# Keys padded by GpSimd, whole stacks loaded once, and maxima over 128 rows in units of two heads

### What is the reference?

```python
# layer 0; layer 2 is the same without the mask, with biases on q and k
qkv = (x @ Wqkv).reshape(b, t, 3, H, hd).transpose(2, 0, 3, 1, 4)
q, k, v = (qkv[0], qkv[1], qkv[2])
scores = jnp.einsum('bhqd,bhkd->bhqk', q, k) * hd ** (-0.5)
scores = jnp.where(causal, scores, -jnp.inf)
attn = jax.nn.softmax(scores, axis=-1)
out = jnp.einsum('bhqk,bhkd->bhqd', attn, v)
out = out.transpose(0, 2, 1, 3).reshape(b, t, c)
return out @ Wproj + bproj
```

### What does the change do?

Group 0 gets its stacks straight from a projection with replicated weights. The other groups are loaded from DRAM in four batches into buffers that hold all eight groups, with a fourth block of rows (zero for queries, 64 at the head's row for keys). GpSimd makes the four masked key copies. Maxima use all 128 rows; the loop goes by units of two heads with eight maxima each, and the turn adds the negated maxima, times 1/64, to the turned queries, in two quarters of 32 rows. Causal scores are taken in three batches instead of four halves. The loops are unrolled. In layer 3 the weight split stands ahead of the first maxima, the key projection uses another bank, and the turned maxima fill 128 rows.

```diff
+        q_st = sb("q_st", [P, NGRP, T], F16)
+        k_st = sb("k_st", [P, NGRP, T], F16)
+        k_pad = sb("k_pad", [P, 2, GH, T], F16)
...
+            def pe_direct(self, pe):
+                for i in range(2):
+                    nc.tensor.matmul(ps[:, i, :], w_rep[:, self.n, i, :, :, :].rearrange("p j q d -> p (j q d)"), xm[:, 0, :],
+                                     start=True, stop=True).then_inc(self.dir_ps.sem, 1)
...
-                last = nc.tensor.matmul(dst, q_max[:, s, t * P:(t + 1) * P], k_head[0:96, s, j, 0:seen[t]],
-                                        start=True, stop=not causal)
+                last = nc.tensor.matmul(dst, q_st[:, i, t * P:(t + 1) * P], k_pad[:, i % 2, j, 0:self.seen[t]],
+                                        start=True, stop=not self.causal)
...
+            def pe_turn(self, pe, u):
+                i, p = divmod(u, 2)
+                half = slice(2 * VW * p, 2 * VW * (p + 1))
+                pe.wait_ge(*self.max_taken.at(8 * u + 8))
+                if u:
+                    pe.wait_ge(*self.max_in.at(u))
+                nc.tensor.matmul(ps[half, 6, :], ident16[:, half], q_st[:, i, :], start=True, stop=False)
                 for t in range(KT):
-                    last = nc.tensor.transpose(ps[0:VW, 6, t * P:(t + 1) * P], neg_max[:, s, t, :], ident[:, :])
+                    last = nc.tensor.matmul(ps[half, 6, t * P:(t + 1) * P], neg_max[:, u % 2, t, :], ident_max[:, :],
+                                            start=False, stop=(t == KT - 1))
...
+            def pe_unit(self, pe, u):
+                maxima(0)
+                maxima(1)
+                self.pe_turn(pe, u)
+                maxima(2)
+                maxima(3)
+                values(0)
+                self.pe_scores(pe, u, 0)
+                self.pe_scores(pe, u, 1)
+                maxima(4)
+                maxima(5)
+                values(1)
+                self.pe_scores(pe, u, 2)
+                maxima(6)
+                maxima(7)
+                if self.ne == 4:
+                    self.pe_scores(pe, u, 3)
...
-            def dve_keys(dve, i, s, uses, j, reuse):
-                if j == 0:
-                    dve.wait_ge(loaded[s], uses * 32 + 64)
-                if reuse:
-                    dve.wait_ge(score_ps, i * 8 - 16 + 2 * j + 2)
-                nc.vector.tensor_scalar(k_head[:, s, j, :], k_stack[:, s, :], headmask[:, j:j + 1], None,
-                                        ALU.mult).then_inc(k_made, 1)
...
+            def pool(self, pool):
+                pool.wait_ge(const_made, 1)
+                if self.layer == 0:
+                    pool.wait_ge(w_bulk, 16 * len(weights))
+                    replicate_pool(1, w_qkv2[:, 0, 0:GH * DH], w_qkv2[:, 1, 0:GH * DH])
+                for i in range(NGRP):
...
+                    if i >= 2:
+                        pool.wait_ge(*self.exp_done.at(2 * self.ne * (i - 1)))
+                    for j in range(GH):
+                        last = nc.gpsimd.tensor_scalar(k_pad[:, i % 2, j, :], k_st[:, i, :], headmask[:, j:j + 1], None, ALU.mult)
+                        if j % 2:
+                            last.then_inc(self.k_made.sem, 1)
...
+            def sp(self, sp):
+                sp.wait_ge(pad_stored, 16 * 8)
+                self.proj.sp_store(sp, 0)
+                self.proj.wait_stored(sp, 0)
+                load(0, 0, 1, 2)
+                load(1, 0, 2, NG)
+                self.proj.sp_store(sp, 1)
+                self.proj.wait_stored(sp, 1)
+                load(2, 1, 0, 1)
+                load(3, 1, 1, NG)
...
         def dve3_body(dve, u):
+            if u % NB == 0 and project:
+                dve3_weights(dve, u // NB + 1)
             if ahead:
                 dve3_maxima(dve, u + 1, 0)
             if u:
                 dve3_sum_lo(dve, u - 1)
-            if u % NB == 0 and project:
-                dve3_weights(dve, u // NB + 1)
```

More of the change, by code:

```diff
@@ L156, in build_program @@
         w_hi = late[:, VRING * T:].bitcast(F16)[:, 0:3 * P].rearrange("p (s n) -> p s n", s=3)
[L157 removed]
+        w_lo = sb("w_lo", [P, 3, P], F16)
         amax = sb("amax", [NB * VW, 2])
[L159 removed]
+        neg_max3 = sb("neg_max3", [P, 2, KT, 2, DW], BF16)
         ps = ctx.enter_context(nc.psum_tensor("ps", [P, 8, T], F32))
[L163 removed]
+        stacked = {layer: nc.dram_tensor(f"stacked{layer}", (2, NB, H, 4, DH, T), F16, kind="Internal").ap()
                    for layer in (0, 2)}
@@ L231, in setup_sp, with replicate_pool @@
                 sp.dma_start(temp[VW * b:VW * b + H, :], a["L1_cond_temperature"].rearrange("a b h -> h (a b)")).then_inc(rows_rest, 16)
+            sp.wait_ge(pad_made, 2)
+            for layer in (0, 2):
+                for b in range(NB):
+                    for i in range(2):
+                        sp.dma_start(stacked[layer][i, b, :, 3, :, :], pad_rows[:, i, :]).then_inc(pad_stored, 16)
+        def replicate_pool(layer, wq, wk):
+            for i, w in enumerate((wq, wk)):
+                for part in range(3):
+                    nc.gpsimd.tensor_copy(w_rep[:, layer, i, :, part, :],
+                                          w.rearrange("p (j d) -> p j d", d=DH)).then_inc(rep_made, 1)
         def setup_pool(pool):
@@ L542, in dve, with __init__, at @@
                         behind(dve, b)
+        class Line:
+            def __init__(self, sem, base):
+                self.sem, self.base = sem, base
+            def at(self, n):
+                return self.sem, self.base + n
+        dir_sems = [sem("dir_ps"), sem("dir_hi"), sem("dir_ready")]
+        qk_sems = [sem("qk_ps"), sem("hi_ready"), sem("lo_ready")]
+        v_sems = [sem("v_ps"), sem("v_ready")]
+        stored_sems = [sem(f"stored{b}") for b in range(NB)]
+        loaded_sems = [sem(f"loaded{n}") for n in range(4)]
+        group_sems = [sem("v_made"), sem("pv_done"), sem("out_free")]
+        max_sems = [sem("max_ps"), sem("max_taken")]
+        turn_sems = [sem("max_turned"), sem("max_in"), sem("k_made")]
+        exp_sems = [sem("score_ps"), sem("exp_done")]
         class Projections:
@@ L548, in __init__ @@
                 self.layer, self.norm, self.w, self.bias = layer, norm, (wq, wk, wv), (bq, bk)
[L549 to L588, removed]
@@ new lines, in pe_keys, with pe_values @@
+            def pe_keys(self, pe, b, i):
+                pe.wait_ge(ln_out, self.norm.count(b))
+                nc.tensor.matmul(ps[:, self.qk_bank[b][i], :], self.w[i], xm[:, b, :], start=True, stop=True).then_inc(self.qk_ps.sem, 1)
+            def pe_values(self, pe, b):
+                for k in range(KT):
+                    last = nc.tensor.matmul(ps[:, self.v_bank[b], k * P:(k + 1) * P], xm[:, b, k * P:(k + 1) * P], self.w[2],
+                                            start=True, stop=True)
+                last.then_inc(self.v_ps.sem, 1)
@@ new lines, in act_direct, with act @@
+            def act_direct(self, act):
+                act.wait_ge(rep_ready, 6)
+                if self.n:
+                    act.wait_ge(mods_done, 6)
+                for i in range(2):
+                    act.wait_ge(*self.dir_ps.at(i + 1))
+                    nc.scalar.activation(split0[:, i, :], ps[:, i, :], ACT.Identity, scale=part_col[:, i:i + 1],
+                                         bias=rep_cb[:, self.n, i:i + 1]).then_inc(self.dir_hi.sem, 1)
+            def act(self, act, b):
+                for i, hi in enumerate((q_hi, k_hi)):
+                    act.wait_ge(*self.qk_ps.at(2 * b + i + 1))
+                    nc.scalar.activation(hi[:, b, :], ps[:, self.qk_bank[b][i], :], ACT.Identity,
+                                         bias=self.bias[i]).then_inc(self.hi_ready.sem, 1)
+                act.wait_ge(*self.v_ps.at(b + 1))
+                nc.scalar.copy(v_all[:, b, :, :, :].rearrange("p g k n -> p k g n"),
+                               ps[:, self.v_bank[b], :].rearrange("p (k g n) -> p k g n", k=KT, g=NG)).then_inc(self.v_ready.sem, 1)
@@ new lines, in sp_store @@
+            def sp_store(self, sp, b):
+                for i, parts in enumerate(((q_hi, q_lo, q_hi), (k_hi, k_hi, k_lo))):
+                    sp.wait_ge(*self.hi_ready.at(2 * b + i + 1))
+                    sp.wait_ge(*self.lo_ready.at(2 * b + i + 1))
+                    for part, tile in enumerate(parts):
+                        sp.dma_start(stacked[self.layer][i, b, :, part, :, :], tile[:, b, :]).then_inc(self.stored[b].sem, 16)
+            def wait_stored(self, sp, b):
+                sp.wait_ge(*self.stored[b].at(16 * 6))
@@ L750, in act_output @@
-            def act_output(act, i):
-                act.wait_ge(pv_done, i + 3)
-                nc.scalar.copy(att_out[:, i, :], ps[:, 7, :]).then_inc(out_free, 1)
-            def sp_load_max(sp, i, s):
-                for dst, kind, rows in ((k_stack[0:96, s, :], 1, 96), (q_max[:, s, :], 0, 96)):
```

(163 more changed lines are left out.)

456 lines of the change are left out of this document (190 added, 266 removed).

### What did one profiled run look like?

One profiled execution on the slowest core, in us unless ns is written; L12 is line 12 of the kernel. 1 busy time (PEld: TensorE's weight loads), 2 busy tenths in 40 slices (PEclk: granted clock), 3 DMA queues, 4 the chain that ended last, 5 costly groups with the idle time before them and its releaser, 6 DMA issues.

```text
span 636.4 us, 8767 instructions
## 1 busy us (share of the span) xinstructions
PE 561.4 (88%) x3112; PEld 208.4 (33%) x3112; DVE 377.2 (59%) x613; ACT 329.5 (52%) x447; POOL 157.7 (25%) x115
## 2 busy tenths in 40 slices
PE   5888989989997779999997949988989898899997
PEld 3544444423342222222222322322323232332233
DVE  6575766324543788788802174777776876765120
ACT  3245555654415246666673635646556565566234
POOL 9200000210000000000110204546554465554400
PEclk9789999999998879999998987989999999999999
DMA  6721000000000220000000000000000000000001
GB/s 204 221 79 38 19 21 23 2 0 1 0 0 1 80 69 21 30 24 19 19 1 12 1 0 13 1 12 6 10 12 1 13 1 13 0 2 1 0 2 33
DMA packets 16148, 16.00 MB, mean 25 GB/s; under 512 B 1747, under 2 KB 14852, under 8 KB 16116
## 3 DMA queue, kind: packets, MB, share of 16 engines
q1 hardware_dynamic: 13508, 10.26, 5.1%
q0 software_dynamic: 1120, 3.61, 1.9%
q10 hardware_dynamic: 1488, 1.70, 0.8%
HBM read 10.91 MB, written 3.67 MB: 23 GB/s over the span
## 4 chain that ended last, share of the span: by engine, by line
PE 61%; DVE 19%; DMA 9%; ACT 4%; SPq 4%; issue 2%; DVEq 0%; ACTq 0%
DMA q_max<-split 8%; PE ps L1173 8%; DVE neg_max L1308 6%; PE ps L679 5%; PE ps L1159 5%; DVE neg_max L732 4%; PE ps L666 4%; PE ps L640 4%; PE ps L1099 4%; PE ps L501 3%; PE ps L1132 3%; DVE k_stack L1286 2%; PE ps L1219 2%; PE ps L496 2%; PE ps L974 2%
## 5 line engine op out<-in xcount | busy, mean ns | idle before, releaser
L732 DVE TENSOR_REDUCE neg_max<-ps 128x1 f32<-128x512 f32 (+3 forms) x256 | 137.0, 583 | 20.5 <-PE ps L643 12.6
L748 ACT ACTIVATE big<-ps 128x1024 f32<-128x1024 f32 (+2 forms) x128 | 107.0, 864 | 66.0 <-PE ps L669 34.8
L640 PE MATMUL ps<-k_head,q_max 96*128 96x512 f16 (+3 forms) x256 | 86.0, 369 | 22.3 <-DVE neg_max L732 12.0
L1308 DVE TENSOR_REDUCE neg_max<-ps 128x2 bf16<-128x1024 f32 x64 | 78.3, 1228 | 44.0 <-PE ps L1132 44.0
L1249 ACT ACTIVATE big<-ps 128x1024 f32<-128x1024 f32 x64 | 65.4, 1022 | 56.2 <-PE ps L1162 56.2
L1349 POOL TENSOR_TENSOR hid<-hid,big 128x1024 f32<-128x1024 f32 x32 | 76.0, 2374 | 14.4 <-ACT big L1249 11.0
L798 POOL COPY v_pad<-v_all 128x128 f32 (+1 forms) x16 | 4.6, 292 | 264.1 <-PE ps L679 191.1
L666 PE MATMUL ps<-q_exp,k_head 128*128 128x512 f16 (+3 forms) x256 | 68.9, 347 | 0.7 <-ACT big L748 0.5
L1173 PE MATMUL ps<-big,w_ada 128*64 128x512 f32 x256 | 68.9, 617 | 0.0
L1349 POOL TENSOR_TENSOR hid<-big 128x1024 f32<-128x1024 f32 x16 | 40.4, 2523 | 102.5 <-ACT big L1249 102.5
L679 PE MATMUL ps<-big,v_pad 128*32 128x512 f32 (+3 forms) x512 | 56.7, 523 | 0.3 <-ACT big L748 0.3
(11 more groups left out here) (206 smaller groups left out, 874.8 us busy)
## 6 DMA issues: line engine op xcount, KB each, us to landing
w_pair<-in_L_cond_W_qkv SPq DMA_DIRECT2D x8, 192.0 KB, 2.8
q_exp<-split SPq DMA_DIRECT2D x14, 96.0 KB
k_stack<-split SPq DMA_DIRECT2D x12, 96.0 KB
q_max<-split SPq DMA_DIRECT2D x12, 96.0 KB
split<-q_hi SPq DMA_DIRECT2D x8, 128.0 KB, 1.8
split<-k_hi SPq DMA_DIRECT2D x8, 128.0 KB, 1.8
w_up<-in_L_cond_W POOLq DMA_DIRECT2D x3, 256.0 KB, 4.5
w_down<-in_L_cond_W POOLq DMA_DIRECT2D x3, 256.0 KB, 5.4
```

The costliest lines, as they stand in the source:

```text
L640: last = nc.tensor.matmul(dst, q_max[:, s, t * P:(t + 1) * P], k_head[0:96, s, j, 0:seen[t]], start=True, stop=not causal)
L732: nc.vector.tensor_reduce(neg_max[:, s, t, DH * j:DH * j + 1], ps[:, max_bank(n, first), 0:seen[t]], AX_X, ALU.max, negate=True).then_inc( ...
L748: nc.scalar.activation(probs[:, s, j, at:at + n], src, ACT.Exp, scale=scale).then_inc(exp_done, 1)
L1308: nc.vector.tensor_reduce(neg_max3[:, u % 2, t, :, 0], ps[:, bank:bank + 2, :], AX_X, ALU.max, negate=True).then_inc(max3_taken, 1)
```

### How long did it take before?

| | before |
|---|---|
| median of 3 runs (lowest, highest) | 636.05 us (635.77, 641.82) |
| the profiled execution, its own time | 638.58 us |
| its span in the profile | 636.4 us |
| TensorE busy (share of the span) | 561.4 us (88%) |
| VectorE busy | 377.2 us (59%) |
| ScalarE busy | 329.5 us (52%) |
| GpSimd busy | 157.7 us (25%) |
| chain that ended last: TensorE, VectorE, DMA | 61%, 19%, 9% |

### What happened to the run time?

Run time went up by 0.92%.

The changed kernel takes 640.62 us (median of 20 runs, 636.79 to 645.60), the kernel before beside it 635.38 us (20 runs): a ratio of 1.0092 with a 95% interval of 1.0067 to 1.0117. It is slower by about 1%; 616 us, between 600 and 633, was forecast.

A forecast was written before the change was run, and what follows sets the result against it. The prediction took TensorE's work, about 11.8 us a group in layer 2, as the bound, the rest waiting for maxima. Gains of 7 us (layer 2), 8 (causal layer) and 5 (weight split) made 20 us: likeliest 616 us, between 600 and 633.

The forecast's parts named there:

- That a group takes 10.7 us in layer 0 and 12.4 us in layer 2: Attention loops: a four-head group falls from 11.7 to 10.7 us (8 us in all) and from 13.3 to 12.4 (7 us).
- That the late padding at the start cancels against starting on half a group: Layer starts: half-group start gains about 2 us a layer; padding awaiting every weight and the second group's late load cancel it.
- That GpSimd's copies fit: Attention loops: GpSimd makes four key copies at about 1562 ns each, some 6.3 us a group, within the period.
- The strongest way to the other side: GpSimd key copies at 3 us each: four take 12 us a group, above the causal layer's period; about 645 us.
- That the moved weight split gives 5 us: Last attention: the 2.72 us split, moved ahead of two maxima, hides partly: 0.7 us seven times, about 5 us.

### Why was the prediction wrong?

The change came out 1% slower (640.62 us, ratio 1.0092) where 20 us less were forecast. The main cause is that the first layer lost 22.3 us, by a late start and a slower loop, which ate the 20.2 us that the last attention gained; the third layer's attention, where 7 us were expected, gave nothing clear of the spread between traces (1.7 us in the pair compared).

In the loops of layers 0 and 2 TensorE computes row maxima (VectorE reduces each), a turn that puts the reduced maxima into the rows of the queries, scores, and value steps that need ScalarE's exponentials.

- **That a group takes 10.7 us in layer 0 and 12.4 us in layer 2.** This is the step that failed most. The sum took TensorE's own work (11.8 us in layer 2), 0.3 us for a second turn, and little else, so it assumed that the waits for maxima go when the loads go. The loads did leave the chain (9% of DMA became 1%), but the waits stayed: the periods rose from 11.57 and 13.15 to 12.51 and 14.24 us. One part is the second turn, which costs 0.67 us a group in layer 0 and 0.56 us in layer 2 by start times, about twice what was written down. What is left (0.27 and 0.53 us), and the waits that the old loop had too, lie in the order: TensorE must have the last reductions ahead of each turn, and six reductions are called for in a row around it (3.68 us of VectorE's work), while VectorE idles elsewhere (90.9 us in all ahead of these reductions, the start included). With only the first value step put ahead of the third and fourth maxima the periods fell to 12.30 and 13.63 us; with all maxima early in the unit layer 0's fell to 10.66 us, about the forecast, with both turns still there. For layer 2 no order that was run came below 13.63 us, and all maxima early gave 14.55 us; there the value step of every second unit then waited for the last exponential of ScalarE (1.19 us in the unit looked at) and the row of reductions came behind it. That the order moves the period is shown; whether an order or a looser wait brings layer 2 below its period before stays open. A smaller slip: 11.7 us was taken for the old period of layer 0, where the row named for it shows 12.00 us and six groups average 11.57.
- **That the late padding at the start cancels against starting on half a group.** This step failed for layer 0. GpSimd waited 8.70 us for the last weight load before it padded the first group, and the first maxima ran at 36.63 us instead of 27.28. With that wait moved behind two groups they ran at 27.17 us and the kernel took 632.8 us, about 8 us less. Even then the first value step came at 50.67 us, not before the 46.79 of the old kernel, so starting on half a group gained nothing here. Projections of the second batch entry and small weight matmuls, which had run ahead of the loop before, now stand among its first maxima and units; no run took them out. In all the first value step came 13.5 us later than before (60.32 against 46.79; 9.5 to 13.5 us over the traces with the same code). In layer 2, with no such wait, it came 9.4 us earlier, counted from the up-projections of layer 0 (89.76 against 99.16), but other traces with the same code there put this gain between 2.4 and 9.4 us. TensorE's granted clock has a share in it, how large was not taken apart: before, it was 0.50 (the level of 1.2 GHz) for 13.6 us of that start, behind a wait of 2.81 us for the first keys and with maxima held up by reductions; in the trace after it stayed at 1.00, though not in every trace of that code (0.68 from 236.5 to 247.0 us in the run with key copies of 8 columns). So the two did not cancel, and the weight wait alone was several times the 2 us written down.
- **That GpSimd's copies fit.** This held: 1561 ns a copy against the 1562 ns taken, 6.47 us a group. The strongest way to the other side, copies so slow that they set the loop, was not what happened. With copies of 8 columns instead of 512, which took GpSimd from 6.47 to 1.44 us a group, the periods stayed at 12.51 and 14.24 us. Nor did the copies slow VectorE: its reductions took 587 ns on average, 583 before. The Trainium skill, page "SBUF — State Buffer", section "Who interferes with whom", says that a reduction never contends with GpSimd; the trace agrees.
- **That the moved weight split gives 5 us.** That it gains was right; the term was too small by a factor of two to three, and the reason was another. The term took the split as 2.72 us of work, of which 0.7 us for every two units would be hidden. But 2.72 us was the time beside a running sum of GpSimd, and in the new place the same operation takes 0.55 us. The kernel before with only this move took 624.99 us (ratio 0.982), 11 to 12 us less, and two units 25.42 us instead of 27.1; the changed kernel without it took 656.08 us, 15 us more. Already before, the shortest of the eight splits took 548 ns, against a median of 2716; the prediction read the long one as the operation's cost. The same section of the Trainium skill says that a VectorE instruction with two SBUF inputs, as the split is, contends with a GpSimd instruction that reads SBUF, and that the order of issue decides which of them blocks; the trace agrees, as the split started 0.22 us behind the sum that it met and ended 0.42 us behind that sum's end.
- **The rest of layer 3's gain.** From the kernel before with only the split moved to the changed kernel, two units fell by another 0.97 us, from 25.42 to 24.45 us. The key projection's own bank and the maxima's matmul over 64 rows instead of 32 stand there; they were not run one by one.

Taken apart by the two traces, the change is: start of layer 0 +13.5 us, its loop +5.6 us (0.94 us six times), its end +3.2 us (the cause stays open), layer 2 -1.7 us, layer 3 -20.2 us, together +0.4 us of the 0.5 us between the two spans. The medians differ by 5.2 us, as the execution profiled before lay 3.2 us above its kernel's median and the one after 1.9 us below.

### What carries over to other kernels?

When a load or an engine leaves the critical chain, write down the next wait in the new order of instructions before booking the gain: the work of the busiest engine is only a lower bound, and an extra hand-over between engines (here the second turn, 0.56 to 0.67 us a group) is paid in every round. When a preparation for a later stage is put ahead of other work on an engine, that work waits too (8.70 us here), so look at what stands behind it. Before a difference of a few microseconds between two traces is given a cause, look whether a second trace of the same code shows it. And when an operation has a minimum far below its median (548 against 2716 ns), find out what ran beside it before taking either as its cost.

### What did the runs show of the hardware?

A VectorE instruction on 128x384 float32 that reads both inputs from SBUF took 0.55 us with GpSimd idle and 2.72 us when started 0.22 us behind a GpSimd sum of 2.52 us, whereas reductions that read PSUM did not change beside GpSimd's copies (587 against 583 ns). How long this instruction took thus hung on its place in the order, by a factor of five. On 128x512 elements a tensor_scalar of GpSimd took 1561 ns on float16 (a multiplication) and 1562 ns on float32 (an addition).
